# A graph network layer: the second-layer bias seeded into PSUM by ScalarE, another spacing of the sorted groups, and a reordered preparation

### Which function is being tuned?

```python
h = relu(layernorm(x))                       # x: 12500 nodes x 64
edge_in = concat([h[dst], edge_attr])        # 400000 edges x 128; the edges are sorted by dst, src is random
out_mask, in_mask = src < dst, src > dst
flow_out = segment_sum(relu(relu(edge_in @ Wo1 + bo1) @ Wo2 + bo2) * out_mask, src)
flow_in  = segment_sum(relu(relu(edge_in @ Wi1 + bi1) @ Wi2 + bi2) * in_mask, src)
result = x + relu(relu(concat([flow_in, flow_out]) @ Wn1 + bn1) @ Wn2 + bn2)   # all fp32
```

### What was edited?

The bias of the second layer was added by a bf16 product of three rows (`ones3`, `bias3`) that opened the accumulation in `ps_z` at each position. After the change only position 0 has it. At the others ScalarE writes a copy of the bias (`b_second`, one row repeated over 128 partitions) into `ps_z`, right behind its own read of `ps_z` for the position before, and the products of the second layer accumulate on it. Sorted groups come one in 3.75 positions after the first batch, where it was one in 4, so that the last of them comes some 40 positions earlier; the units of the last batch end 4 positions before the end, where it was 16. In the preparation GpSimd no longer subtracts the indices (VectorE compares them instead), the nodes are normalized in place for all steps ahead of the loop, the key work of VectorE is spread otherwise over the steps, the columns begin at step 7 and not at step 6, and the small stores go out within the loop.

```diff
@@ -27,7 +27,7 @@
 
-SPACING = (3, 4, 4, 4, 4, 4)
+SPACING = (3, 3.75, 3.75, 3.75, 3.75, 3.75)
 PER_BATCH = 32
@@ -45,6 +45,7 @@
 HOT = 16
+LAST = 4
 SAMES = 5
@@ -93,11 +94,13 @@
         ends = []
+        due = 1.0
         for n in range(SORTED):
-            self.order.append((False, next(scattered)))
+            while len(self.order) < int(due):
+                self.order.append((False, next(scattered)))
             ends.append(len(self.order))
             self.order.append((True, n))
-            self.order += [(False, next(scattered)) for _ in range(SPACING[n // PER_BATCH] - 2)]
+            due += SPACING[n // PER_BATCH]
         self.order += [(False, g) for g in scattered]
@@ -162,7 +165,7 @@
             begin = ends[(batch + 1) * PER_BATCH - 1] + 7
-            end = ends[(batch + 2) * PER_BATCH - 1] + 7 if batch + 1 < BATCHES else self.length - 16
+            end = ends[(batch + 2) * PER_BATCH - 1] + 7 if batch + 1 < BATCHES else self.length - LAST
             mine = []
@@ -445,9 +446,9 @@
 
-        N_WEIGHTS = 12
+        N_WEIGHTS = 14
         N_CONST = 9
-        COLS_FROM = 6
+        COLS_FROM = 7
         zeros = keep["zeros"]
@@ -487,21 +488,22 @@
                 clear_tables(sp, keep["zeros"], pieces, tables_zeroed, EARLY + s, EARLY + s + 1)
-            with nc.allow_non_contiguous_dma(reason="one base a group, once"):
-                sp.wait_ge(base_made, 1)
-                sp.dma_start(bases.rearrange("b q -> q b"), base_i[:]).then_inc(bases_out, 16)
-
-            sp.wait_ge(rows_made, 1)
-            sp.dma_start(row_keys.rearrange("(b q) k -> q b k", q=P),
-                         rows_u.rearrange("q b k e -> q b (k e)")).then_inc(rows_stored, 16)
-            sp.wait_ge(order_made, SB)
-            sp.dma_start(order_keys.rearrange("(b q) e -> q b e", q=P), order_r).then_inc(order_stored, 16)
-            sp.wait_ge(bases_out, 16)
-            sp.dma_start(keep["base_row"][:], bases.rearrange("(a b) q -> a (b q)", a=1)).then_inc(bases_in, 16)
-
-            sp.wait_ge(biases_split, 3)
-            for k in range(3):
-                sp.dma_start(keep["bias3"][k:k + 1, :], b_parts[:, k, :]).then_inc(biases_in, 16)
+                if s == COLS_FROM + 1:
+                    sp.wait_ge(order_made, SB)
+                    sp.dma_start(order_keys.rearrange("(b q) e -> q b e", q=P), order_r).then_inc(order_stored, 16)
+                    with nc.allow_non_contiguous_dma(reason="one base a group, once"):
+                        sp.wait_ge(base_made, 1)
+                        sp.dma_start(bases.rearrange("b q -> q b"), base_i[:]).then_inc(bases_out, 16)
+                    sp.wait_ge(biases_split, 3)
+                    for k in range(3):
+                        sp.dma_start(keep["bias3"][k:k + 1, :], b_parts[:, k, :]).then_inc(biases_in, 16)
+                if s == COLS_FROM + 3:
+                    sp.wait_ge(bases_out, 16)
+                    sp.dma_start(keep["base_row"][:], bases.rearrange("(a b) q -> a (b q)", a=1)).then_inc(bases_in, 16)
+                if s == steps - 2:
+                    sp.wait_ge(rows_made, 1)
+                    sp.dma_start(row_keys.rearrange("(b q) k -> q b k", q=P),
+                                 rows_u.rearrange("q b k e -> q b (k e)")).then_inc(rows_stored, 16)
             clear_tables(sp, keep["zeros"], pieces, tables_zeroed, EARLY + steps, len(pieces))
@@ -537,17 +539,12 @@
 
-            pool.wait_ge(src_in, 16 * 5)
-            pool.wait_ge(dst_in, 16 * 5)
-            pool.tensor_tensor(apart, src_i[:], dst_i[:], ALU.subtract).then_inc(subtracted, 1)
             pool.wait_ge(rstd_made, 1)
...
                     pool.wait_ge(rstd_made, 2)
-                if s >= 2:
-                    pool.wait_ge(hT_tr, s - 1)
-                pool.tensor_tensor(normed[:, s % 2, :, :], x_sb[:, nodes_of(s), :],
+                pool.tensor_tensor(x_sb[:, nodes_of(s), :], x_sb[:, nodes_of(s), :],
                                    rstd[:, nodes_of(s)].unsqueeze(2).to_broadcast([P, STEP, FEAT]),
@@ -555,17 +552,18 @@
                                    proj_parts[:, s % RING3, :, 1, :], ALU.subtract).then_inc(third_made, 1)
-            for s in range(2):
+            for s in range(steps):
                 norm(s)
             for s in range(steps):
-                if s + 2 < steps:
-                    norm(s + 2)
                 third(s)
...
                 act.dma_start(b_row[:, at:at + b.shape[0]], b.rearrange("(a n) -> a n", a=1)).then_inc(weights_in, 16)
+            for d, b in enumerate((bi2, bo2)):
+                act.dma_start(keep["b_second"][:, d * FEAT:(d + 1) * FEAT],
+                              b.rearrange("(a n) -> a n", a=1).to_broadcast([P, FEAT])).then_inc(weights_in, 16)
             for dst_ap, src_ap in (
@@ -640,6 +638,7 @@
             second_part(steps - 1)
+            out_column(NB - 1)
 
@@ -735,30 +734,32 @@
 
-            dve.wait_ge(subtracted, 1)
-            link(nc.vector.tensor_scalar(slot_r[:], apart, 0.0, float(sh.padded - 1), ALU.is_equal, ALU.mult))
+            dve.wait_ge(src_in, 16 * 5)
+            dve.wait_ge(dst_in, 16 * 5)
             dve.wait_ge(var_made, 2)
...
             invert(1, second)
+            link(nc.vector.tensor_tensor(out_r[:], src_i[:], dst_i[:], ALU.is_equal))
+            rest_of(1)
             dve.wait_ge(const_made, N_CONST)
-            link(nc.vector.tensor_tensor(src_r, src_i[:], slot_r[:], ALU.max))
-            link(nc.vector.tensor_scalar(out_r[:], apart, 0.0, None, ALU.is_lt))
+            link(nc.vector.scalar_tensor_tensor(src_r, out_r[:], float(sh.padded - 1), src_i[:], ALU.mult, ALU.max))
+            rest_of(2)
+            link(nc.vector.tensor_tensor(out_r[:], src_r, dst_i[:], ALU.is_lt))
             for b in range(SB):
...
             link(nc.vector.tensor_scalar(place[:], place[:], 0.5, None, ALU.subtract))
-            rest_of(1)
+            rest_of(3)
             link(nc.vector.scalar_tensor_tensor(slot_r[:], src_r, 2.0, out_r[:], ALU.mult, ALU.add))
-            rest_of(2)
+            rest_of(4)
             dve.wait_ge(order_made, SB)
             link(nc.vector.scalar_tensor_tensor(key_r, dst_i[:], 2.0, out_r[:], ALU.mult, ALU.add))
-            rest_of(3)
+            rest_of(5)
             link(nc.vector.tensor_reduce(dmin[:], dst_i[:], AX_X, ALU.min))
-            rest_of(4)
+            rest_of(6)
             link(nc.vector.tensor_reduce(dmax[:], dst_i[:], AX_X, ALU.max))
-            rest_of(5)
             link(nc.vector.tensor_scalar(dmin[:], dmin[:], float(sh.padded - WINDOW), None, ALU.min))
@@ -770,18 +771,16 @@
             for s in range(COLS_FROM, steps):
+                b = s - COLS_FROM
+                if b:
+                    slot_column(b - 1)
                 rest_of(s)
-                b = s - COLS_FROM
-                if b < NB:
-                    rows = rows_of(b)
-                    if b == NB - 1:
-                        rows.then_inc(rows_made, 1)
-                if 1 <= b <= NB:
-                    slot_column(b - 1)
-                if b == SB + 2:
+                rows = rows_of(b)
+                if b == NB - 1:
+                    rows.then_inc(rows_made, 1)
+                if b == SB + 1:
                     order_columns()
-            for b in range(steps - COLS_FROM, NB + 1):
-                slot_column(b - 1)
+            slot_column(NB - 1)
             dve.wait_ge(flag_tr, 1)
@@ -799,7 +798,7 @@
                 for t in range(STEP):
-                    last = nc.tensor.transpose(ps_hT[0:FEAT, t * P:(t + 1) * P], normed[:, s % 2, t, :], ident[:])
+                    last = nc.tensor.transpose(ps_hT[0:FEAT, t * P:(t + 1) * P], x_sb[:, s * STEP + t, :], ident[:])
                 last.then_inc(hT_tr, 1)
@@ -841,7 +840,8 @@
                     turn_slot_and_key(s - COLS_FROM)
-            assert steps - COLS_FROM == NB + 1
+            turn_out(NB - 1)
+            assert steps - COLS_FROM == NB
             nc.tensor.transpose(ps_hT[0:1, 0:P], wide1[:], ident[:]).then_inc(flag_tr, 1)
@@ -1230,16 +1231,17 @@
                     pe.wait_ge(hidden_made, c + 1)
-                    if c >= 1:
-                        pe.wait_ge(both_made, c)
-                    nc.tensor.matmul(
-                        ps_z[:].rearrange("p (t n) -> p t n", t=TILES), keep["ones3"][:],
-                        keep["bias3"][:, B_SECOND:B_SECOND + 2 * FEAT].unsqueeze(1).to_broadcast([3, TILES, 2 * FEAT]),
-                        start=True, stop=False)
+                    if c:
+                        pe.wait_ge(seeded, c)
+                    else:
+                        nc.tensor.matmul(
+                            ps_z[:].rearrange("p (t n) -> p t n", t=TILES), keep["ones3"][:],
+                            keep["bias3"][:, B_SECOND:B_SECOND + 2 * FEAT].unsqueeze(1)
+                            .to_broadcast([3, TILES, 2 * FEAT]), start=True, stop=False)
                     for t in range(TILES):
...
```

(14 more changed lines are left out.)

### Where does the old version spend its time?

How to read it: one execution, slowest core, us unless ns; L and a number is a source line. 1 busy time by engine, 2 the same in 40 slices (tenths; PEclk the granted TensorE clock), 3 DMA queues, 4 the chain that set the end, 5 groups by cost and what they waited for, 6 DMA issues and landing times. The chain is left out here.

```text
span 5029.1 us, 118209 instructions
## 1 busy us (share of the span) xinstructions
PE 4521.4 (90%) x34838; PEld 3557.9 (71%) x34838; DVE 3896.8 (77%) x15641; ACT 2524.1 (50%) x5352; POOL 3922.1 (78%) x2414
## 2 busy tenths in 40 slices
PE   3499889999999999999999999999999999999955
PEld 3366667777777777777777777777777777778833
DVE  6366568888788888888888888888888778899934
ACT  3377655555555555555555555555555555521122
POOL 4288888888888888888888888888888888885572
PEclk8699999999999999999999999999999999999977
DMA  6577676666666666666666676666666666653376
GB/s 231 176 149 139 122 132 113 113 114 118 108 123 114 111 117 112 106 125 114 111 115 113 108 126 115 112 113 119 106 131 112 109 112 111 106 95 65 53 137 191
DMA packets 941197, 602.99 MB, mean 120 GB/s; under 512 B 698607, under 2 KB 823796, under 8 KB 938235
## 3 DMA queue, kind: packets, MB, share of 16 engines
q1 hardware_dynamic: 481688, 470.46, 32.3%
q0 software_dynamic: 340512, 81.19, 26.9%
q10 hardware_dynamic: 118374, 43.74, 3.5%
HBM read 430.12 MB, written 164.93 MB: 118 GB/s over the span
## 5 line engine op out<-in xcount | busy, mean ns | idle before, releaser
L1368 POOL DMA_INDIRECT flow<-flow_sb,slot_u x2360 | 3830.4, 1623 | 854.9 <-issue 653.7
L1194 PE MATMUL ps_s<-tile_sb,hot 128*128 128x193 bf16 x13790 | 1411.2, 249 | 172.7 <-DVE hot L1076 157.2
L1194 PEld LDWEIGHTS ps_s<-tile_sb,hot 128*128 128x128 bf16 x13790 | 1185.1, 100 | 324.3 <-DVE hot L1076 289.6
L1076 DVE TENSOR_SCALAR hot<-count,offset 128x512 bf16<-128x512 uint16 x4128 | 1312.5, 378 | 6.3 <-PE ps_s L1194 0.4
L1240 PE MATMUL ps_z<-w_second,hidden 128*128 128x128 f32 x6256 | 928.6, 293 | 0.0
L1240 PEld LDWEIGHTS ps_z<-w_second,hidden 128*128 128x128 f32 x6256 | 777.2, 195 | 181.3 <-issue 181.3
L1310 ACT ACTIVATE hidden<-ps_h 128x512 f32<-128x512 f32 x782 | 466.2, 596 | 777.6 <-PE ps_h L1253 777.1
L1250 PE MATMUL ps_h<-maskedT,w_edge 128*128 128x512 f32 x1564 | 828.8, 612 | 0.0
L1262 PEld LDWEIGHTS ps_f<-both,same 128*128 128x128 f32 x4720 | 625.5, 193 | 235.8 <-issue 190.9
L1285 ACT ACTIVATE maskedT<-ps_t 128x512 f32<-128x512 f32 x782 | 459.0, 587 | 523.7 <-PE ps_t L1227 501.5
L1122 DVE SCALAR_TENSOR_TENSOR same<-keys_sb,col,tri 128x128 f32<-128x128 uint16 x2360 | 687.9, 344 | 0.0
(11 more groups left out here) (133 smaller groups left out, 3639.3 us busy)
## 6 DMA issues: line engine op xcount, KB each, us to landing
keys_sb<-row_keys SPq DMA_DIRECT2D x590, 256.0 KB
edges_sb<-in_edge_attr SPq DMA_DIRECT2D x782, 128.0 KB
order_sb<-order_keys SPq DMA_DIRECT2D x192, 256.0 KB
flow<-flow_sb,slot_u POOLq DMA_INDIRECT x2360
stash<-in_order ACTq DMA_DIRECT2D x192, 196.0 KB
tile_sb<-stash SPq DMA_DIRECT2D x96, 392.0 KB, 3.9
window<-proj SPq DMA_DIRECT2D x782, 31.5 KB
keys_sb<-row_keys SPq DMA_DIRECT2D x192, 128.0 KB
```

What stands on the lines that cost most here:

```text
L1076: nc.vector.tensor_scalar(hot[:, u % HOT, 0:unit["width"]], keep["count"][:, 0:unit["width"]], offset[:, c % 2, at:at + 1], None, ALU.is_e ...
L1194: last = nc.tensor.matmul(ps_s[:, q % 3, side * SPAN:(side + 1) * SPAN], hot[:, u % HOT, b * P:(b + 1) * P], tile_sb[:, unit["lot"] % FIN, ...
L1368: pool.indirect_dma_start(out=tables[c], out_offset=bass.IndirectOffsetOnAxis(ap=slot_u[:, k % FLOWS, t:t + 1], axis=0), in_=flow_sb[:, k ...
```

### What were the times without the change?

| | us |
|---|---|
| median of 3 runs (lowest to highest) | 5029.06 (5028.99 to 5034.23) |
| profiled execution: time, span | 5030.84, 5029.1 |
| PE (TensorE) busy | 4521.4 |
| VectorE (DVE) busy | 3896.8 |
| ScalarE (ACT) busy | 2524.1 |
| GpSimd (POOL) busy | 3922.1 |

### Faster or slower?

Change in run time: -3.3%.

| | before | after |
|---|---|---|
| median of 4 runs (lowest to highest), us | 5029.02 (5028.49 to 5034.23) | 4865.22 (4854.82 to 4874.78) |
| profiled execution: time, span, us | 5030.84, 5029.1 | 4854.82, 4853.1 |
| busy PE, VectorE, ScalarE, GpSimd, us | 4521.4, 3896.8, 2524.1, 3922.1 | 4187.3, 3904.4, 2944.9, 3883.1 |

The ratio is 0.9672, with a 95% interval of 0.965 to 0.9693: 164 us less by the medians. The profiled execution is the fastest of the four after, so the two traces differ by more, 176.0 us.

A forecast was written before the change was run, and what follows sets the result against it. GpSimd's indirect DMAs, 1.90 us for each of 2360, were taken as the bound, with TensorE close behind. The sum was 5029 - 126 (waits in the DMA stream) - 28 (preparation) = 4875 us, range 4825 to 4930.

The forecast's parts named there:

- GpSimd's DMAs are the bound: Edge phase: GpSimd's indirect DMAs set the pace, 4478 us at 1.90 us for each of 2360, with TensorE close behind.
- The spared product pays for the denser sorting: Middle positions: without the 0.31 us bias product TensorE wants 5.4 us at one in 3.75, GpSimd 5.57.
- The forecast's rival: ScalarE's seed lengthens the loop through ScalarE and TensorE by 0.3 us a position, about 5060 us; slower given 0.025.
- The last batch: End of the edge phase: units spread from 23 over some 75 positions; 75 of 201 us of waits remain, 126 saved.
- The preparation: Ahead of the edge phase: no 7.7 us subtraction, no waits for normalized tiles, fewer stores behind the last step; 28 us saved.

### Why the time came out as forecast, and which step did not hold

The forecast was 4875 us (4825 to 4930), 154 us saved; measured were 4865 us, 164 us saved. It had two gains: 126 us in the stream of indirect DMAs, and 28 us in the preparation. Between the two traces, which differ by 176 us, the stream gave 112 us and the preparation 64. So the stream came out 14 us too high and the preparation 36 us too low; that the sum came within 10 us is partly luck. One reason given for the stream was wrong as well.

**The cause.** GpSimd's 2360 indirect DMAs, 1.94 us apart, bound the edge phase before, up to its last tenth, and bind it after; the time fell because their stream starts about 64 us earlier and no longer starves while the last batch is added up: there VectorE was busy 96% and GpSimd 54% before, and they are at 78% and 83% after. Their spacing is the same in both traces over the first nine tenths of the groups, and went from 2.38 to 1.955 us in the last tenth, which is 100 us of the 112 us by which the stream grew shorter. With the preparation alone the kernel took 4958.0 us beside 5026.3 us. With the last units ending 4 positions before the end as well, the ratio to the kernel before went from 0.9861 to 0.9759, about 51 us. With the spacing of one in 3.75 on top it went to 0.9653, about 53 us more; on one chip the two steps together are 4958.0 - 4855.5 = 102.6 us.

**GpSimd's DMAs are the bound: right.** With a quarter of them left out and all else as it is the kernel took 4457.9 us, some 400 us less, and GpSimd then waited 883 us for `flow_sb`. This was known only from waits when it was forecast; the run shows it.

**The spared product pays for the denser sorting: wrong.** By the forecast's own numbers TensorE, with the product, would have wanted 5.56 + 0.13 = 5.69 us a position at one in 3.75, more than GpSimd's 5.57, so the product's 0.31 us had to go first. An estimate made before the product was put back went further, added 0.3 us of waits to TensorE's work and gave 70 to 130 us for it. With the product put back and all else as after, the kernel took 4855.5 us, 0.9653 of the kernel before, where the changed kernel has 0.9672. Both sides of the comparison were mis-sized. TensorE was busy 5.62 us a position, 98% of the time, and not 5.69. GpSimd's DMAs came 1.94 us apart and not 1.90, because the 1.90 had left out its waits for landed DMAs, so its side was 1.94 x 4 x 0.733 = 5.69 us; the changed kernel took 5.70. The product just fitted in. TensorE's waits were not a cost of their own either: VectorE had to wait for a buffer of `slot_u` that GpSimd's DMAs had not yet freed, 148 us in 2000 in the kernel after, and TensorE then waited for VectorE's one-hot tiles. As TensorE gets more to do, VectorE's wait vanishes (9.9 us with the product) and the time stands still. The Trainium skill, "Perfetto Trace Analysis", section "Identifying the Most-Contended Engine", says that the busy share of matmuls is no good measure of how close TensorE is to its roofline, and points to the rate of useful work (MFU) and the busy share of the weight loads. The trace agrees: with matmuls at 98% of the time the weight loads were at 78%, and the kernel was not bound there.

**The seed brings nothing, and costs a little.** At one in 4 the kernel took 4972.6 us with it and 4958.0 without; with the later end of the units 4909.9 and 4896.9 us; at one in 3.75 the ratios are 0.9672 and 0.9653, from two sets of runs. All three medians point the same way, by 10 to 15 us, but the intervals of the ratios overlap in each pair. The forecast's rival, the seed in ScalarE's loop growing a position by 0.3 us, did not come: ScalarE does 781 seeds of 602 ns, 470 us in all, mostly in time in which it waited for the products of the first layer, a wait that fell from 777 to 337 us. (The rival's 5060 us does not follow from its terms: 0.3 us on each of 782 positions is 235 us, which on 4875 us makes 5110.) What the small cost is was not found. The traces of the pair at the later end have the same span, 4895.2 us, since the one with the seed is the fastest of its five runs and the other the median. Two things differ in the same direction in all three pairs. The time between indirect DMAs for which the profile shows no releaser is 673 to 677 us with the seed and 659 to 667 without. TensorE's mean granted clock is 0.955 to 0.965 with it and 0.967 to 0.975 without, where TensorE is the busier. Whether either makes the cost no run tells.

The Trainium skill, "PSUM — Partial Sum Buffer", section "The four PSUM rules", says that ScalarE's writes neither set nor clear the written-bits, that a product without the start flag (`start=True` in the program) adds to what ScalarE wrote where the bit is set and overwrites it where the bit is clear, and that the only seed safe either way is 0. The change stands on the first of these cases: position 0 keeps the bias product with the start flag, and every later position accumulates on the seed. No run here took that first product away.

**The last batch: right, a little small in its rest.** The forecast left 75 us of 201 us of waits in the stream, a figure without a working; 104.5 us remained (89.2 for landed DMAs, 12.1 for `flow_sb`, 3.2 for `slot_u`), so the waits fell by 97 us and not by 126. The part that was aimed at, the wait for `flow_sb`, went from 117 to 12 us. What was overlooked is that the wait for landed DMAs did not fall but rose by 11 us. The rest of the 112 us came from what the forecast had held fixed: the DMAs' own time fell by 38 us and the time between them rose by 24.

**The preparation: mis-sized, 28 us for 64.** The step had three terms: the subtraction of 7.7 us ahead, the waits for normalized tiles in the loop, and the stores behind the last step. None of them had a figure of its own in the sum. The issues of SyncE show what they came to. Before, the first and the last store of a step, and the first load of the edge phase, in their order (start us, us):

```profile
59.39 0.33 SPq L486 DMA_DIRECT2D proj<-proj_parts  x1
...
209.70 0.33 SPq L486 DMA_DIRECT2D proj<-proj_parts  x1
...
233.52 0.34 SPq L988 DMA_DIRECT2D edges_sb<-in_edge_attr  x1
```

And after:

```profile
59.92 0.33 SPq L487 DMA_DIRECT2D proj<-proj_parts  x1
...
155.26 0.33 SPq L487 DMA_DIRECT2D proj<-proj_parts  x1
...
168.52 0.35 SPq L989 DMA_DIRECT2D edges_sb<-in_edge_attr  x1
```

The first store did not move, so leaving out the subtraction brought nothing there: GpSimd now normalizes all steps before its first part of the loop, which began at 53.6 us before and at 56.3 us after. The stores behind the last step went from 23.8 to 13.3 us, 10.5 us. The loop went from 150.3 to 95.3 us, from 11.6 to 7.3 us a step. That 55 us was the term that had been taken for small. GpSimd's waits before its part of each step show its size, before and then after (us, times, longest):

```profile
POOL proj_parts L556 <- ACT proj_parts L612: 95.5, 14, 9.9
```

```profile
POOL proj_parts L553 <- ACT proj_parts L610: 40.1, 12, 10.9
```

They do not show who held the loop up. TensorE's waits in it do. Before, between the first and the last store:

```profile
PE ps_col L817 <- DVE cols L710: 39.1, 6, 6.9
...
PE ps_hT L802 <- POOL normed L550: 26.6, 6, 8.1
```

And after:

```profile
PE ps_proj L811 <- DVE sums L693: 19.0, 5, 7.7
...
PE ps_col L816 <- DVE cols L709: 11.0, 5, 8.0
```

The wait for normalized tiles, the one that the forecast named, explains the first half at most. All six of these waits end by 113.6 us. From the first store to the seventh the loop took 61.8 us before and 39.3 after, 22.5 us less; VectorE's work on the keys changed its place there too. From the seventh store to the last it took 88.5 us before and 56.1 after, 32.5 us less, and there TensorE never waited for normalized tiles. One step of that stretch before (start us, us):

```profile
147.82 2.09 DVE L694 TENSOR_TENSOR sums<-ps_proj,proj_parts 128x1024 f32<-128x1024 f32 x2 [8.19 <-ACT proj_parts L606]
149.38 0.94 POOL L550 TENSOR_TENSOR normed<-x_kept,rstd 128x448 f32<-128x448 f32 x1
...
153.04 0.73 DVE L710 TENSOR_SCALAR cols<-ps_col,spare 128x512 int16<-128x512 f32 x1
...
153.92 1.10 PE L817 MATMUL ps_col<-ident,slot_r 128*128 128x128 f32 x4 [6.46 <-DVE cols L710]
...
155.67 1.70 PE L802 MATMUL ps_hT<-ident,normed 128*64 128x128 f32 x7
...
161.96 2.09 DVE L694 TENSOR_TENSOR sums<-ps_proj,proj_parts 128x1024 f32<-128x1024 f32 x2 [8.19 <-ACT proj_parts L606]
```

The nodes were normalized by 150.3 us and transposed only from 155.7. TensorE was waiting for VectorE to copy the previous columns (`cols`), VectorE made that copy behind its part of the step (`sums`) and its work on the rows, and that part waited for the projection of the same step, through TensorE and ScalarE: a ring of three engines, 14.1 us a step. In the new program VectorE copies the columns ahead of its part of the step, and most steps there took 5.9 to 6.7 us. So 32.5 of the 55 us were gained where that ring stood, which the forecast did not have, and at most 22.5 us can be the normalization that it had. That the order of VectorE's work opened the ring is read from the traces and the program; the columns also begin a step later, and nothing of this was tried alone.

### What carries over to other kernels?

Ask of a wait who made it, before it is added to an engine's work: TensorE's waits here were GpSimd's pace handed on through two buffers, and TensorE went from 92 to 98% busy at no cost. Work taken off an engine that is not the bound returns as waits, so look first for the stretches in which the bound engine starves and move the work of others out of them. In a pipelined loop, look at what stands behind a wait in each engine's order without needing what is waited for: a copy of columns behind such a wait tied three engines into a ring of 14.1 us a step, and the same copy ahead of it left most steps at 5.9 to 6.7 us.

### What was unexpected of the hardware?

With the bias product on TensorE it was busy 98% of 2000 us at a granted clock of 1.00, the 2.4 GHz level, and GpSimd issued as many DMAs in that time (1035) as with TensorE at 92% (1031). An indirect DMA took GpSimd 1.55 us at the least and as the median, but 315 of the 2360 before and 276 after took over 1.7 us, up to 4.9 us, together 133 and 95 us above the least; what holds these up no run here tells. The Trainium skill, "Perfetto Trace Analysis", section "DMA Instruction — SWDGE (GPSIMD)", says that such an instruction ends for the profiler when its descriptors are made, not when the data has moved. The trace agrees in that GpSimd issues the next DMA 0.3 us after the last while VectorE and ScalarE wait for an earlier one to land, 497 and 152 us in the kernel after.
